# Criss-cross attention: the exps' transposes move ahead of the own keys' projection, and the row lines share one ring

**Profiler page.** One profiled execution on the slowest core, in us unless ns is written; L12 is line 12 of the kernel. 1 busy time (PEld: TensorE's weight loads), 2 busy tenths in 40 slices (PEclk: granted clock), 3 DMA queues, 4 the chain that ended last, 5 costly groups with the idle time before them and its releaser, 6 DMA issues.

```text
span 513.0 us, 11258 instructions; the slowest of 8 cores (510.7 to 513.0 us)
## 1 busy us (share of the span) xinstructions
PE 475.5 (93%) x3190; PEld 370.5 (72%) x3190; DVE 313.7 (61%) x622; ACT 221.6 (43%) x587; POOL 287.3 (56%) x297
## 2 busy tenths in 40 slices
PE   2899999999999999975999999999999999999997
PEld 1766667767777676634878888888888888888885
DVE  0355545455545555557767676767776777677773
ACT  1455555555455555463344244424442444244410
POOL 1365555555566666454754755475547564666460
PEclk9989999999999999997999999999999999999999
DMA  8999999999999999966464586457755775578222
GB/s 229 314 337 297 301 300 305 299 290 301 282 323 262 314 298 276 320 192 157 155 190 146 158 248 197 153 160 229 197 167 162 213 213 161 163 206 234 95 82 83
DMA packets 26769, 115.55 MB, mean 225 GB/s; under 512 B 3262, under 2 KB 3262, under 8 KB 16606
## 3 DMA queue, kind: packets, MB, share of 16 engines
q1 hardware_dynamic: 26710, 114.83, 73.9%
HBM read 81.20 MB, written 33.55 MB: 224 GB/s over the span
## 4 chain that ended last, share of the span: by engine, by line
PE 86%; ACT 4%; DMA 3%; issue 3%; DVE 1%; SPq 1%; ACTq 0%; DVEq 0%
PE ps_y L980 11%; PE ps_y L982 11%; PE ps_y L981 11%; PE ps_z L928 11%; PE ps_t L936 6%; PE ps_t L970 6%; PE ps_y L849 5%; PE ps_p L914 3%; DMA tiles<-x_rows 3%; PE ps_z L955 3%; PE ps_z L953 3%; PE ps_z L954 3%; PE ps_y L867 3%; PE ps_y L869 3%; PE ps_y L868 3%
## 5 line engine op out<-in xcount | busy, mean ns | idle before, releaser
L454 POOL TENSOR_TENSOR x_lo<-tiles,x_hi 128x512 fp32r<-128x512 f32 x64 | 82.5, 1291 | 105.2 <-ACT x_hi L552 105.1
L448 POOL TENSOR_TENSOR t_lo<-tiles,t_hi 128x1024 fp32r<-128x1024 f32 x29 | 68.5, 2363 | 67.9 <-ACT t_hi L498 67.7
L980 PE MATMUL ps_y<-wv_hi,t_hi 128*128 128x512 f32 x256 | 105.9, 414 | 0.6 <-DVE t_lo L726 0.6
L562 ACT ACTIVATE t_hi<-ps_t 128x512 fp32r<-128x512 f32 x64 | 38.1, 595 | 148.3 <-PE ps_t L970 148.2
L982 PE MATMUL ps_y<-wv_hi,t_lo 128*128 128x512 f32 x256 | 100.4, 392 | 0.0
L981 PE MATMUL ps_y<-wv_lo,t_hi 128*128 128x512 f32 x256 | 99.8, 390 | 0.0
L460 POOL TENSOR_TENSOR xb<-tiles,gbv 128x512 f32<-128x512 f32 x64 | 82.5, 1290 | 1.2 <-DVE ost L756 1.2
L756 DVE SCALAR_TENSOR_TENSOR ost<-ps_y,scale,xb 128x512 f32<-128x512 f32 x64 | 48.0, 750 | 45.2 <-PE ps_y L982 43.7
L442 POOL COPY qk_own<-qk_row 64x128 f32<-64x128 f32 x128 | 52.1, 407 | 35.1 <-DVE qk_row L644 22.6
L721 DVE COPY x_turned<-ps_t 128x512 f32<-128x512 f32 x40 | 27.7, 691 | 62.5 <-PE ps_t L936 62.5
L726 DVE TENSOR_TENSOR t_lo<-ps_t,t_hi 128x512 fp32r<-128x512 f32 x64 | 44.1, 690 | 26.9 <-ACT t_hi L562 26.8
(11 more groups left out here) (75 smaller groups left out, 880.3 us busy)
## 6 DMA issues: line engine op xcount, KB each, us to landing
tiles<-x_rows SPq DMA_DIRECT2D x31, 1024.0 KB, 10.4
row_sums<-ost SPq DMA_DIRECT2D x64, 256.0 KB, 6.9
tiles<-x_cols SPq DMA_DIRECT2D x16, 1024.0 KB, 9.5
tiles<-row_sums SPq DMA_DIRECT2D x15, 1024.0 KB, 7.7
out<-ost SPq DMA_DIRECT2D x15, 1024.0 KB, 6.1
x_lines_in<-x_lines SPq DMA_DIRECT2D x16, 512.0 KB, 8.9
x_lines_in<-x_lines SPq DMA_DIRECT2D x16, 256.0 KB, 8.0
tiles<-x_rows SPq DMA_DIRECT2D x4, 256.0 KB, 7.9
```

The lines of the kernel that those rows point to most:

```text
L448: nc.gpsimd.tensor_tensor(own_part(t_lo, g), own_tile(g), f32(own_part(t_hi, g)), ALU.subtract).then_inc(own_lo_ok, 1)
L454: nc.gpsimd.tensor_tensor(x_lo[:, r, :], x_col(c, r), f32(x_hi[:, r, :]), ALU.subtract).then_inc(xcl_ok, 1)
L980: nc.tensor.matmul(bank, t_hi[:, r, l], wv_hi[:, ck, :], start=ck == 0, stop=False)
```

**Starting point.**

| what | value |
|---|---|
| median of 3 runs | 515.87 us (514.59 to 544.71) |
| the profiled execution: time, span | 514.53 us, 513.0 us |
| TensorE (PE) busy | 475.5 us, 93% |
| VectorE (DVE) busy | 313.7 us, 61% |
| GpSimd (POOL) busy | 287.3 us, 56% |
| ScalarE (ACT) busy | 221.6 us, 43% |
| chain of waits that ended last | PE 86%, ACT 4%, DMA 3%, issue 3% |
| DMA | 115.55 MB, 225 GB/s over the span |
| granted TensorE clock, mean of a core | 0.989 to 0.997 |

**Computes.**

```python
q = einsum('oc,bchw->bohw', Wq, x) + bq      # x: (4, 512, 128, 128), Wq, Wk: (64, 512)
k = einsum('oc,bchw->bohw', Wk, x) + bk
v = einsum('oc,bchw->bohw', Wv, x) + bv      # Wv: (512, 512)
energy_H = einsum('bchw,bciw->bhwi', q, k)   # along a column; its diagonal is -inf
energy_W = einsum('bchw,bchj->bhwj', q, k)   # along a row
attn = softmax(concatenate([energy_H, energy_W], axis=-1), axis=-1)
out = einsum('bciw,bhwi->bchw', v, attn_H) + einsum('bchj,bhwj->bchw', v, attn_W)
return gamma[0] * out + x
```

**Change tried.** On TensorE, the two exps' transposes move from behind `project_own` and the second turned line to right behind `project_other`; the other turned lines then follow `project_own` without a break. ScalarE copies the exps out (`pt_high`) before any turned line of the iteration. The loaded and the turned lines share one ring of 16 slots of one line, a slot for each line in its order; the groups load 1, 1, 2, 1 and then 2, 1 by turns, each DMA waiting for the line sixteen before its last. `pt_row` now lies in the memory of `joined`, which the column stage alone uses.

```diff
-LOADED = (2, 1)
+LOADED = (1, 1, 2, 1) + (2, 1) * ((H // LINES - 4) // 2)
+LOADED_TO = [sum(LOADED[:g]) for g in range(H // LINES + 1)]
-L_RING = 3
+LINE_RING = 16
+L_RING = LINE_RING // LINES
-T_RING = 8
...
-        x_lines_in = sb("x_lines_in", [P, L_RING, LOADED_MOST * C])
-        x_turned = sb("x_turned", [P, T_RING, C])
+        row_lines = sb("row_lines", [P, LINE_RING, C])
...
-        pt_row = sb("pt_row", [P, 2, OWN])
+        pt_row = joined[:, :, 0:OWN]
...
         def x_row(g, r):
-            if r >= LOADED[g.s]:
-                return x_turned[:, g.turned(r) % T_RING, :]
-            return x_lines_in[:, g.n % L_RING, r * C:(r + 1) * C]
+            return row_lines[:, g.line(r) % LINE_RING, :]
...
             def load_lines(g):
-                if g.n >= L_RING:
-                    sp.wait_ge(z_mm, (g.n - L_RING + 1) * LINES)
+                if not g.loaded():
+                    return
+                wait(sp, z_mm, (g.n - L_RING) * LINES + g.loaded())
...
             def keep_turned(g, r):
                 act.wait_ge(xt_mm, g.turned(r) + 1)
-                wait(act, z_mm, g.turn_free(r))
+                wait(act, z_mm, g.line(r) - LINE_RING + 1)
...
                     exps(weigh)
                 if g == NR - 1:
                     row_factor(weigh)
-                if turn:
-                    turn_even(turn, 0, 1)
                 if weigh:
                     pt_high(weigh)
-                if turn:
-                    turn_even(turn, 1)
+                for r in turn.turned_lines() if turn else ():
+                    if turn.turned(r) % 2 == 0:
+                        keep_turned(turn, r)
...
                     row_sums(now)
                 if project:
                     project_other(project)
-                    turn_x(project, 0, 1)
-                    project_own(project)
-                    turn_x(project, 1, 2)
                 if weigh:
                     transpose_exps(weigh)
                 if project:
-                    turn_x(project, 2)
+                    turn_x(project, 0, 1)
+                    project_own(project)
+                    turn_x(project, 1)
                 if energy:
                     energies(energy)
```

More of the change, by code:

```diff
@@ L39 @@
 GP = LINES * P
-LOADED = (2, 1)
-LOADED_MOST = max(LOADED)
-TURNED_TWO = 2 * LINES - sum(LOADED)
-TURNED_ALL = H // LINES // 2 * TURNED_TWO
+LOADED = (1, 1, 2, 1) + (2, 1) * ((H // LINES - 4) // 2)
+LOADED_TO = [sum(LOADED[:g]) for g in range(H // LINES + 1)]
 PAIRS = LINES // 2
@@ L95, in loads, with loaded, lines_landed @@
         return self.n // ring + 1
+    def loaded(self):
+        return LOADED[self.n]
     def turned(self, r):
-        first = self.n // 2 * TURNED_TWO + self.s * (LINES - LOADED[0])
-        return first + r - LOADED[self.s]
+        return self.n * LINES - LOADED_TO[self.n] + r - self.loaded()
     def turned_lines(self):
[L104 to L111, removed]
+        return range(self.loaded(), LINES)
+    def lines_landed(self):
+        return sum(LOADED[g] > 0 for g in range(self.n % L_RING, self.n + 1, L_RING)) * 16
     def all_line(self, r):
@@ L305, in load_lines @@
             def load_lines(g):
-                if g.n >= L_RING:
-                    sp.wait_ge(z_mm, (g.n - L_RING + 1) * LINES)
[L309 to L312, removed]
+                if not g.loaded():
+                    return
+                wait(sp, z_mm, (g.n - L_RING) * LINES + g.loaded())
+                first = g.n % L_RING * LINES
+                sp.dma_start(row_lines[:, first:first + g.loaded(), :].rearrange("p r n -> p (r n)"),
+                             x_lines[LOADED_TO[g.n] * P:LOADED_TO[g.n + 1] * P]
+                             .rearrange("(p r) n -> p (r n)", r=g.loaded())).then_inc(xt_in[g.n % L_RING], 16)
             def load_cols(c):
@@ L388, in _ @@
                     load_cols(group(NR + g - COLS_AT))
-                if row(g + L_RING):
-                    load_lines(row(g + L_RING))
+                if row(g + 3):
+                    load_lines(row(g + 3))
                 if g == NR - LATE:
@@ L572, in wv_high @@
                 nc.scalar.activation(wv_hi[:, ck, :], xb[:, ck, :], ACT.Copy).then_inc(wv_hi_ok, 1)
[L574 to L577, removed]
             act.wait_ge(w_in, 16)
@@ L719, in keep_turned @@
                 dve.wait_ge(xt_mm, g.turned(r) + 1)
-                wait(dve, z_mm, g.turn_free(r))
+                wait(dve, z_mm, g.line(r) - LINE_RING + 1)
                 nc.vector.tensor_copy(x_row(g, r), ps_t[1][:, :]).then_inc(turned_ok[1], 1)
@@ L917, in row_sums @@
             def row_sums(g):
-                pe.wait_ge(xt_in[g.n % L_RING], g.loads(L_RING) * 16)
+                wait(pe, xt_in[g.n % L_RING], g.lines_landed())
                 pe.wait_ge(pth_ok, g.u + 1)
@@ L925, in row_sums @@
                         wait(pe, zw_ok, (g.n - 1) * PAIRS + pair + 1)
-                    if r >= LOADED[g.s]:
+                    if r >= g.loaded():
                         pe.wait_ge(turned_ok[g.turned(r) % 2], g.turned(r) // 2 + 1)
@@ L959, in transpose_stats @@
                 pe.wait_ge(exp_ok, NR)
-                pe.wait_ge(turned_ok[0], (TURNED_ALL + 1) // 2)
+                pe.wait_ge(turned_ok[0], (NR * LINES - LOADED_TO[NR] + 1) // 2)
                 nc.tensor.transpose(ps_t[0][0:H // 2, 0:P], row_top[:, :], ident[:, :])
@@ L1063 @@
             "x_rows": rows.reshape(CK, P, NR, GP).transpose(2, 1, 0, 3).reshape(NR, P, TILE),
-            "x_lines": rows.reshape(C, NR // 2, 2 * LINES, W)[:, :, [s * LINES + r for s in range(2) for r in range(LOADED[s])]]
-            .transpose(1, 3, 2, 0).reshape(NR // 2, P, sum(LOADED) * C),
+            "x_lines": np.concatenate([rows[:, g * LINES:g * LINES + LOADED[g]].transpose(2, 1, 0).reshape(-1, C)
+                                   for g in range(NR) if LOADED[g]]),
             "x_cols": own.reshape(C, H, NC, LINES).transpose(2, 1, 3, 0).reshape(NC, P, TILE),
```

**Outcome.** Run time went down by 1.3%.

The changed kernel took 508.62 us (median of 4 runs, 508.02 to 548.38) and the kernel before, beside it, 515.7 us (median of 4 runs, 514.59 to 544.71). The ratio is 0.9866, with a 95% interval of 0.9841 to 0.9891. The highest figure of either kernel is a run in which one die ran at a lower clock, and the ratio leaves such runs out.

What follows compares the result with a forecast made beforehand. TensorE's row stage was taken as held down by DMA: the 14.9 us wait less 1 to 2 us given back left 13 us, which the DMA rate cut to 8 us; 515.9 - 8 = 508 us, range 500 to 516 us.

Steps and rivals of the forecast that it cites:

- The energies' wait goes: Row stage, TensorE: the energies' wait for ScalarE's copied exps, 14.9 us in 31 waits, goes, hidden by the own keys.
- The exps' own margin: Row stage: exps done about 0.3 us before the other keys' products end; 1 to 2 us of the gain given back.
- The start: First group: the prediction named no cost of its own here.
- The DMA ceiling: Row stage: full engines move 298 to 307 GB/s, so only some 7 us can be shed of TensorE's 13 us.
- the lead: Row stage: transfers land about 10 us before their use, which can absorb a part of the DMA deficit.
- The ring: Row stage loads: 47 and 81 lines loaded and turned instead of 48 and 80, under 1 us; no ring waits.

Runs made afterwards that it cites:

- rings alone: The changed kernel with the old order on TensorE and ScalarE, keeping the shared ring and moved memory; 513.03 us beside 513.86 us of the kernel before, ratio 0.9989.
- a turned line ahead: The changed kernel with the first turned line's transposes ahead of the exps' transposes; 505.14 us beside 513.86 us of the kernel before, ratio 0.9828.

**Why the prediction was right on the time and wrong on three of its steps.**

The main cause of the measured gain is the order on TensorE: with the exps' transposes ahead of the own keys' products, the energies no longer wait for ScalarE's copy of the exps. That wait fell from 14.9 us to 0.7 us in the row stage. The order alone, with both old rings, took 507.95 us beside 513.86 us; the shared ring alone took 513.03 us.

**The energies' wait goes: right.** The prediction took the 14.9 us for a real cost and expected all of it to go, because the exps were done long before the transposes of them ran. The steady groups fell from 6.63 us to 6.28 us on the average (159.15 and 150.60 us for 24).

**The exps' own margin: mis-sized.** The prediction saw that the exps are done only about 0.3 us ahead of their new place and gave back 1 to 2 us for it. In the trace the new wait for ScalarE is 0.44 us in every second group. With one turned line's transposes put ahead of the exps', 24 groups went from 150.6 to 145.1 us, so the give-back was 5.5 us in those groups alone. The margin had been read in one group of the old kernel, where TensorE was itself late by its wait for the copy. ScalarE's chain (last kept line, own tile, keys, exps) took 3.16 us in that group, and from its start to the end of the other keys' products it was 3.49 us. These are the rows of the kernel before that give it, with the exps' end at 129.52 and the products' at 129.85 us:

```profile
126.36 0.60 ACT L543 ACTIVATE x_turned<-ps_t 128x512 f32<-128x512 f32 x1
...
128.69 1.16 PE L849 MATMUL ps_y<-tiles,wqk 128*64 128x128 f32 x16
...
129.32 0.20 ACT L527 ACTIVATION_READ_ACCUMULATOR probs<-ps_p,row_top 128x1 f32 x1
```

In a waiting group of the changed kernel the chain took 3.15 us as before, from 118.75 to 121.90 us, but TensorE's part from the same start to the end of those products took only 2.96 us. TensorE comes to the place 0.53 us earlier against a chain that is as long as before. Of these, 0.24 us were the energies' wait for the copy in that group of the old kernel; the rest was not split up.

**The start: not in the sum.** In the first group ScalarE's exps stand behind the copy of a tile that has only just landed. Before the change TensorE did the own keys' products meanwhile. In the new order it idles for 1.7 to 3.0 us, and on the four of eight cores that idled longest it then ran at half clock for a while. The second energies started 2.1 us later on the average. With the old place for the first group alone they started at 26.0 us instead of 28.5 us, and the kernel took 504.56 us beside 513.73 us of the kernel before.

**The DMA ceiling: wrong.** The prediction divided the rate by the DMA share in three stretches, got 298 to 307 GB/s, and took it for the most that the engines would move; this cut 13 us to about 7 or 8 us. The changed kernel moved 313 to 316 GB/s from 80 to 160 us, and its 24 steady groups and the four ahead of them shed 10.0 us, more than the 7 us that the ceiling allowed the whole stage. With 28 of its 32 line loads left out, the share fell from 0.97 to 0.83 and the 24 groups stayed at 150.6 us. What stood in place of the ceiling was the exps' wait for ScalarE and the loss at the start. The idea was not empty: the ceiling lies one step further. With the exps' wait gone too, all eight cores moved 314 or 315 GB/s at a share of 0.99 to 1.01. The lead, from the landing of a group's loaded lines to their use, shrank from 7.4 us in the 6th group to 1.8 us in the 28th, TensorE waited for lines on every core, and the end of the row stage grew by 4.3 us, to 23.4 us; with the line loads left out from that kernel it was 18.7 us and the kernel took 499.0 us. So full engines gave 314 to 315 GB/s here, not 298 to 307. The prediction also counted on the lead to absorb a part of the deficit; in the changed kernel it did shrink, from 8.8 to 7.1 us, and it was never used up in the steady groups. The Trainium skill ("HBM Reference", Specifications) gives each of two cores that share a memory domain about 358 GB/s; these mixed loads and stores reached 309 to 318 GB/s in the steady stage, and here the measurement decides. Why the engines move more at the same share in a shorter group was not tested.

So the figure of 508 us is partly luck; it came out of two errors that cancelled each other: a DMA limit that did not bind, and give-backs by ScalarE and the start that were set too small or left out. The ring was rightly taken as worth under 1 us (0.8 us).

**What stays open.** The waits that stand in rows don't add up to the gain. In 24 groups the energies' waits were 11.4 us, and the new waits are 5.6 us; that makes 5.8 us, and 8.55 us were gained. The other 2.7 us came off with the order alone as well (150.3 us), so they aren't the ring's. The timelines show 1.7 us of them: in the new order the energies start while the transposes ahead of them still run, and with a wait between the two they can't. In one group of the changed kernel these are the transposes ahead of the energies; they end at 131.14 us, and the energies start at 131.07 us:

```profile
130.54 0.60 PE L927 MATMUL ps_t<-ident,tiles 128*128 128x128 f32 x4
```

Without the idle time, the way from the last transpose to the energies took 0.27 us a group before and takes 0.20 us now, on all eight cores. So each wait cost the overlap with the next matmul as well. Ends of matmuls are modelled in the profile, so the split between idle time and overlap is rough, and the last 1 us wasn't traced to a cause.

The end of the row stage, from the 30th energies to the last row sums, is 1.3 us longer than before, and the granted clock goes with it core by core. Before, no core fell to 1.2 GHz there, and it took 17.8 us on each. In the changed kernel six of eight cores fell, and it took 18.9 to 20.1 us on them; on the other two it took 18.8 us, with 0.7 and 1.3 us of waits for loaded lines. With the rings alone, five cores fell and took 18.8 to 19.0 us, and the three at full clock took 17.9 us; with the order alone, two fell (18.5 and 19.7 us), and the other six took 17.5 us. The slowest core shows it, first in the kernel before and then in the changed one (busy time by stretch; the granted clock is the third figure from the end):

```profile
213.20:231.00 17.80, 14.83 (x112) 7.98 (x112) 10.42 (x28) 9.93 (x29) 9.39 (x14) 1.00 0.74 229
```

```profile
206.50:226.60 20.10, 17.34 (x113) 8.43 (x112) 11.05 (x29) 10.13 (x29) 11.55 (x16) 0.83 0.86 270
```

Why the clock fell there on more cores than before stays open.

**What to carry to other kernels.**

When a copy between two uses of one bank holds the first engine up, look for independent work to put between the producer and the copy's reader; here the own keys' products hid it. Then ask what now stands directly behind the moved operation, and measure its margin from the time at which the engine will come there without the old wait, not from the times in the old trace. Check the first and the last groups by themselves: their engines wait for other things than the steady ones do. A DMA share near 1 isn't by itself a limit; a lead of the loads that shrinks from group to group is, and so is a wait for a transfer.

**What the runs showed of the hardware that had not been expected.**

- From 54 to 204 us the DMA share was 0.97 to 0.98 at 296 to 305 GB/s before, on the eight cores, and 0.97 to 1.00 at 309 to 315 GB/s after. It told little of the room left. The landing times told more: 8.4 to 9.3 us for a load of two lines before, 10.1 to 13.3 us after, and 13.4 to 17.2 us with a turned line ahead, at 314 to 315 GB/s. The cores differ so much that one core's landing time decides nothing; the lead did, as it ran out in that last kernel alone.
- On core 0 an idle time of 2.41 us at 22 to 25 us was followed by a fall of the granted clock to 1.2 GHz (mean 0.79 from 24 to 32 us on core 0), and there was none in the same kernel without the idle time. The page "TensorE: Matmul & The Clock Gate" of the Trainium skill (What's actually happening) puts the lower clock down to recent idleness of TensorE; the trace agrees in that the fall came behind the idle time. It didn't come on every core: four of eight had it, after 2.2 to 3.0 us of idling, and the four that idled for 1.7 us did not. In other runs the two overlap: a core with a turned line ahead idled for 2.9 us and kept the full clock, and a core of the kernel before fell after 1.5 us.
- Eight matmuls of the own keys, with the same operands, took 3.08 us around that fall and 1.89 us without it.
